# A four-layer graph and expert network on one core: value products behind the table products, scatters at a lag of seven, a maximum by halving, and half of a product ahead of the messages

## What was changed

The value products of the first layer are made after its tables, and the slots of weights are ordered to suit; the last two slices of Ww load once the nodes are turned. The scatters run seven tiles behind the gathers instead of twelve. The maximum halves 3,072 columns by pairs down to 24 and reduces those. In the second layer the products of the node features with the upper half of W3 are made between the first and the second block of attribute products, kept in SBUF (known) with the bias, and added at the end to those of the sums. The first eight source gathers go before the destination additions, and in the first round the messages stand before the attribute products.

```diff
@@ -43,7 +43,7 @@
 SE = P
 RING = 8
 RING0 = 6
-LATE0 = 12
+LATE0 = 7
 PAIRS = ET // 2
 
 RING1 = 3 * SUB
@@ -236,7 +236,9 @@
         holdf = hold[:, :, :].rearrange("p a b -> p (a b)")
         cp2 = holdf[:, 2048:2048 + 2 * NODES].rearrange("p (a n) -> p a n", a=2)
         cpl = holdf[:, 2816:2816 + 2 * NODES].rearrange("p (t n) -> p t n", t=NT)
+        known = node_rows1[:, 0, :, :].rearrange("p t n -> p (t n)").rearrange("p (m n) -> p m n", m=KT)
         qsum = sb("qsum", [P, 2, 12])
+        rowmax = holdf[:, 0:NODES * HEADS // 2]
 
         qT = hold[:, :, :].rearrange("p a b -> p (a b)")[:, 0:3072].rearrange("p (a c n) -> p a c n", a=2, c=3)
 
@@ -344,11 +346,12 @@
             return base, *before
 
         W = {}
+        for k in range(6):
+            W["ww", k] = stream(a["L0_gnn_Ww"][k * P:(k + 1) * P, :].unsqueeze(1), 1, (table_g, 6 if k < 4 else 12))
+
+        plan.append("late_weights")
         for c in range(2):
             W["wv", c] = stream(node_rows(a["L0_gnn_Wv"], c), 2, (value_g, NT))
-        for k in range(6):
-            W["ww", k] = stream(a["L0_gnn_Ww"][k * P:(k + 1) * P, :].unsqueeze(1), 1, (table_g, 6 if k < 4 else 12))
-
         late_ww = {6: hold[:, 0, 0:SW], 7: hold[:, 2, 0:SW]}
         f0, f0_before, f0_base = reserve(6, EXPERTS, (down_g, UP1))
 
@@ -359,8 +362,11 @@
         for c in range(2):
             W["w2", c] = stream(node_rows(a["L1_gnn_W2"], c), 2, (agg_g, NT))
         plan.append("edges1")
-        for c in range(4):
-            W["w3", c] = stream(node_rows(a["L1_gnn_W3"], c), 2, (mish_g, ET + KT))
+        for c in range(2):
+            W["w3", c] = stream(node_rows(a["L1_gnn_W3"], c), 2, (mish_g, KT))
+        plan.append("messages1")
+        for c in range(2, 4):
+            W["w3", c] = stream(node_rows(a["L1_gnn_W3"], c), 2, (mish_g, ET + 2 * KT))
         for c in range(2):
             W["w4", c] = stream(node_rows(a["L1_gnn_W4"], c), 2, (node_g, NT))
         plan.append("ffn1")
@@ -411,7 +417,7 @@
 
         def message_at(kind, b, s):
 
-            return SUB * b + s + 1 if kind == "m" else ET + s + 1
+            return KT + {"m": SUB * b, "u": ET}[kind] + s + 1
 
         def mish_place(kind, b, s):
 
@@ -435,9 +441,12 @@
             for dst, name in ((srcc, "src_c"), (dstc, "dst_c"), (typc, "typ_c"), (ewc, "ew_c")):
                 sp.dma_start(dst[:, :], a[name]).then_inc(edges_loaded, 16)
 
-            def layer0():
+            def late_weights():
+                sp.wait_ge(turned, KT)
                 for k, slot in late_ww.items():
                     sp.dma_start(slot, a["L0_gnn_Ww"][k * P:(k + 1) * P, :]).then_inc(x_loaded, 16)
+
+            def layer0():
                 for w in range(2):
                     for t in range(NT):
                         sp.wait_ge(tab_sum, 2 * (w * NT + t) + 2)
@@ -472,16 +481,22 @@
                 for half in range(2):
                     sp.dma_start(attr[half * 64:half * 64 + 64, :], a["L1_gnn_W1"][2 * DIM:2 * DIM + 64, :]).then_inc(at_loaded, 16)
 
-                def load_attr(b):
-                    sp.wait_ge(at_lo, b + 1)
-                    for half in range(2):
-                        sp.dma_start(attr[half * 64:half * 64 + 64, :], a["attrT"][:, b * BLK:(b + 1) * BLK]).then_inc(at_loaded, 16)
-
-                for w in range(2):
-                    load_attr(w)
-                    for t in range(NT):
-                        sp.wait_ge(tab_sum, 12 + w * NT + t + 1)
-                        sp.dma_start(rows1[w][t * P:(t + 1) * P, :], node_rows1[:, w, t, :]).then_inc(rows0_written[w], 16)
+                load_attr(0)
+                write_rows(0)
+
+            def load_attr(b):
+                sp.wait_ge(at_lo, b + 1)
+                for half in range(2):
+                    sp.dma_start(attr[half * 64:half * 64 + 64, :], a["attrT"][:, b * BLK:(b + 1) * BLK]).then_inc(at_loaded, 16)
+
+            def write_rows(w):
+                for t in range(NT):
+                    sp.wait_ge(tab_sum, 12 + w * NT + t + 1)
+                    sp.dma_start(rows1[w][t * P:(t + 1) * P, :], node_rows1[:, w, t, :]).then_inc(rows0_written[w], 16)
+
+            def messages1():
+                load_attr(1)
+                write_rows(1)
                 for b in range(2, NB):
                     load_attr(b)
 
@@ -533,7 +548,7 @@
                         sp.wait_ge(expert3_g, i * (2 * NT) + NT * (v - 1))
                         load(i * 2 + v, v)
 
-            parts = {"layer0": layer0, "edges1": edges1, "ffn1": ffn1, "ffn2": ffn2, "ffn3": ffn3}
+            parts = {"late_weights": late_weights, "layer0": layer0, "edges1": edges1, "messages1": messages1, "ffn1": ffn1, "ffn2": ffn2, "ffn3": ffn3}
             for item in plan:
                 if isinstance(item, str):
                     parts[item]()
@@ -618,13 +633,15 @@
                                         compute_op=ALU.add).then_inc(gathered[slot], 16)
 
             pool.wait_ge(rows0_written[0], 32 * NT)
-            for n in range(ET + BEHIND1):
+            for n in range(2 * SUB):
+                gather_sources(n)
+            pool.wait_ge(rows0_written[1], 32 * NT)
+            for n in range(2 * SUB - BEHIND1):
+                add_destinations(n)
+            for n in range(2 * SUB, ET + BEHIND1):
                 if n < ET:
                     gather_sources(n)
-                if n == BEHIND1:
-                    pool.wait_ge(rows0_written[1], 32 * NT)
-                if n >= BEHIND1:
-                    add_destinations(n - BEHIND1)
+                add_destinations(n - BEHIND1)
 
             deviations(1)
             def signs(j, i):
@@ -821,13 +838,13 @@
                     act.wait_ge(m_used, SUB * (b - 1) + s + 1)
                 act.activation(mh[:, s, :], mz[:, s, :], ACT.Copy).then_inc(msg_hi, 1)
 
-            attr_high(0)
-            attr_high(1)
+            for q in range(3):
+                attr_high(q)
             for i in range(-2, NB):
                 nc.scalar.preload_act_table_set("sigmoid_and_others")
                 mish_angles(z_and_m_tiles(i))
-                if i + 4 <= NB:
-                    attr_high(i + 4)
+                if i + 5 <= NB:
+                    attr_high(i + 5)
                 nc.scalar.preload_act_table_set("trig_and_small")
                 for tile in m_tiles(i):
                     mish_weight(tile)
@@ -1012,8 +1029,6 @@
                     if after is not None:
                         after(t)
 
-            values(0, 0, "L0_gnn_bv")
-            dve.wait_ge(small_loaded, 16 * N_SMALL)
             for g in range(12):
                 w, r = divmod(g, 6)
                 t, c = divmod(r, 2)
@@ -1025,6 +1040,8 @@
                     dve.tensor_tensor(dst, bank[g % 4][:, :], rows[:, 1 + c, :], ALU.add).then_inc(tab_sum, 1)
                 else:
                     dve.tensor_copy(dst, bank[g % 4][:, :]).then_inc(tab_sum, 1)
+            values(0, 0, "L0_gnn_bv")
+            dve.wait_ge(small_loaded, 16 * N_SMALL)
 
             def leaky(e):
 
@@ -1069,7 +1086,12 @@
 
             for t in range(NT):
                 dve.wait_ge(big_loaded[t], 16)
-                step(dve.tensor_reduce(mneg[:, t, :], big[:, t, :].rearrange("p (n h) -> p h n", h=HEADS), AX.X, ALU.max))
+                width = NODES * HEADS // 2
+                step(dve.tensor_tensor(rowmax[:, 0:width], big[:, t, 0:width], big[:, t, width:2 * width], ALU.max))
+                while width > 3 * HEADS:
+                    width //= 2
+                    step(dve.tensor_tensor(rowmax[:, 0:width], rowmax[:, 0:width], rowmax[:, width:2 * width], ALU.max))
+                step(dve.tensor_reduce(mneg[:, t, :], rowmax[:, 0:width].rearrange("p (n h) -> p h n", h=HEADS), AX.X, ALU.max))
                 step(dve.tensor_scalar(mneg[:, t, :], mneg[:, t, :], -1e30, -1.0, ALU.max, ALU.mult), max_r)
 
             def turned_weights(h):
@@ -1318,8 +1340,13 @@
                         dve.wait_ge(msg_lo, SUB * (b - 1) + s + 1)
                     ins = dve.tensor_tensor(mz[:, s, :], bank[s][:, :], row(1, "L1_gnn_b2"), ALU.add)
                 else:
-                    ins = dve.tensor_scalar(mz[:, s, 0:NODES], bank[s][:, 0:NODES], b3c[:, s:s + 1], None, ALU.add)
+                    ins = dve.tensor_tensor(mz[:, s, 0:NODES], bank[s][:, 0:NODES], known[:, s, :], ALU.add)
                 ins.then_inc(m_in, 1)
+
+            def known_part(m):
+
+                dve.wait_ge(mish_g, m + 1)
+                dve.tensor_scalar(known[:, m, :], bank[m][:, 0:NODES], b3c[:, m:m + 1], None, ALU.add).then_inc(m_in, 1)
 
             def mish_out(tile):
 
@@ -1339,10 +1366,19 @@
             for w in range(2):
                 for t in range(NT):
                     table_row(w * NT + t)
-                if w == 0:
-                    attr_low(1)
-            for i in range(-2, NB + 1):
-                z_in, z_out, m_now = i + 2 < NB, 0 <= i + 1 < NB, 0 <= i < NB
+                attr_low(1 + w)
```

(48 more changed lines are left out.)

## What the kernel has to compute

```python
# layer 0, graph: attention over node pairs that have an edge
xn = layernorm(x); v = xn @ Wv + bv
z = leaky_relu(xn[src] @ Ww[:512] + xn[dst] @ Ww[512:] + bw)       # 1024 wide
logit = per_head(z) @ Wa + ba                                      # 8 heads
table[src, dst, :] = logit                                         # 384 x 384 x 8, NONE elsewhere
w = exp(table - max(table, axis=dst)); y = elu((w / w.sum()) @ v)
x = x + layernorm(y + xn) * gamma + beta
# layer 0, feed-forward: 8 experts, 2 of them for each node
# layer 1, graph: messages over the edges
h = mish(xn[src] @ W1[:512] + xn[dst] @ W1[512:1024] + edge_attr @ W1[1024:] + b1)
m = mish(h @ W2 + b2)
agg = segment_sum(m, dst, 384)
u = mish(concat([xn, agg]) @ W3 + b3) @ W4 + b4
x = x + layernorm(u + xn) * gamma + beta
# then a ternary gated feed-forward, and layers 2 and 3
```

## Where the time went without the edit

| what | value |
|---|---|
| median of three runs | 1831.21 us |
| profiled execution, its own time / its span | 1830.75 us / 1829.0 us |
| mean granted TensorE clock | 0.88 |
| busy: PE, DVE, ACT, POOL | 80%, 47%, 31%, 22% of the span |
| edge loop of the first layer (100 to 300 us), PE busy per 50 us | 45.90, 42.25, 38.23, 35.54 us |
| 300 to 350 us: PE busy, granted clock | 4.50 us, 0.50 |
| second layer, 750 to 800 us: PE busy, granted clock | 24.64 us, 0.69 |
| second layer, 850 to 1000 us: PE busy per 50 us | 49.18, 49.20, 47.88 us |
| L1034, DVE addition of 128x1024 float32 | 1217 ns |
| first message product of the second layer starts at | 788.99 us |

### Profiler output for the unedited kernel

One profiled execution on the slowest core, in us unless ns is written; L12 is line 12 of the kernel. 1 busy time (PEld: TensorE's weight loads), 2 busy tenths in 40 slices (PEclk: granted clock), 3 DMA queues, 4 the chain that ended last, 5 costly groups with the idle time before them and its releaser, 6 DMA issues.

```text
span 1829.0 us, 18027 instructions
## 1 busy us (share of the span) xinstructions
PE 1465.0 (80%) x5877; PEld 916.7 (50%) x5878; DVE 866.7 (47%) x1772; ACT 569.0 (31%) x1208; POOL 402.6 (22%) x330
## 2 busy tenths in 40 slices
PE   6798774448889997579999985688594979997699
PEld 3354432446666665235555552454274644874244
DVE  2377652564122112256666645774694322662332
ACT  1055431411111111267777732452131210431010
POOL 1377663000000000453445000232000000730000
PEclk9899986567999999779999998899655899998899
DMA  8487761411667433563446001222001245630122
GB/s 282 175 290 227 228 199 51 169 29 53 214 219 262 145 102 116 135 140 76 96 100 156 1 23 52 70 69 86 0 1 34 71 165 168 200 86 23 46 69 86
DMA packets 116168, 215.60 MB, mean 118 GB/s; under 512 B 13296, under 2 KB 55920, under 8 KB 115328
## 3 DMA queue, kind: packets, MB, share of 16 engines
q1 hardware_dynamic: 77760, 112.31, 18.1%
q0 software_dynamic: 29952, 88.30, 17.6%
q10 hardware_dynamic: 8384, 14.07, 2.5%
HBM read 201.08 MB, written 13.57 MB: 117 GB/s over the span
## 4 chain that ended last, share of the span: by engine, by line
PE 59%; DVE 16%; issue 10%; DMA 7%; POOL 4%; ACT 4%; DVEq 0%; POOLq 0%; ACTq 0%; SPq 0%
PE bank L1639 21%; PE bank L1891 8%; PE bank L2149 5%; PE bank L2107 5%; DMA pair_logits<-logit,pair 4%; PE bank L1904 4%; PE bank L1691 2%; PE bank L1801 2%; PE bank L1925 2%; PE bank L1847 1%; DVE work L1329 1%; PE bank L1622 1%; POOL edge_rows L586 1%; PE bank L1739 1%; POOL big L633 1%
## 5 line engine op out<-in xcount | busy, mean ns | idle before, releaser
L574 POOL TENSOR_TENSOR rstd<-varp,half 128x3 f32<-128x3 f32 x12 | 12.5, 1044 | 875.7 <-DVE varp L987 589.4
L1639 PE MATMUL bank<-wring,hold 128*128 128x512 f32 x384 | 176.7, 606 | 7.4 <-DVE hold L1304 7.4
L1639 PE MATMUL bank<-wring,xT 128*128 128x512 f32 x288 | 130.8, 614 | 3.1 <-ACT xT L670 3.1
L1639 PEld LDWEIGHTS bank<-wring,hold 128*128 128x128 f32 x384 | 73.6, 194 | 89.0 <-issue 74.2
L710 ACT ACTIVATE leak<-bank 128x512 f32<-128x512 f32 x96 | 52.1, 594 | 162.2 <-PE bank L1792 162.2
L1622 PE MATMUL bank<-ident,xn 128*128 128x128 f32 x96 | 22.5, 425 | 99.4 <-DVE xn L990 99.4
L1249 DVE SCALAR_TENSOR_TENSOR big<-bank,b1e,big 128x128 f32<-128x128 f32 (+1 forms) x64 | 24.5, 384 | 155.6 <-ACT big L759 155.6
L1792 PE MATMUL bank<-ident,edge_rows 128*128 128x128 f32 x384 | 56.2, 293 | 48.0 <-DVE edge_rows L1036 47.9
L1801 PE MATMUL bank<-leak,wsel 128*8 128x256 f32 x384 | 94.0, 401 | 0.4 <-DVE logit L1052 0.4
L1639 PEld LDWEIGHTS bank<-wring,xT 128*128 128x128 f32 x288 | 56.4, 197 | 74.9 <-issue 70.3
L2149 PE MATMUL bank<-wring,xT 128*128 128x512 f32 x192 | 87.5, 602 | 0.0
(11 more groups left out here) (323 smaller groups left out, 3246.0 us busy)
## 6 DMA issues: line engine op xcount, KB each, us to landing
wring<-in_L_ffn_W SPq DMA_DIRECT2D x64, 512.0 KB, 4.8
more<-in_L_ffn_W SPq DMA_DIRECT2D x48, 512.0 KB, 5.6
wring<-in_L_ffn_experts SPq DMA_DIRECT2D x16, 512.0 KB, 4.4
wring<-in_L_gnn_W SPq DMA_DIRECT2D x12, 512.0 KB, 5.9
pair_logits<-big ACTq DMA_DIRECT2D x3, 1536.0 KB, 9.0
big<-pair_logits SPq DMA_DIRECT2D x3, 1536.0 KB, 10.1
wring<-in_L_gnn_W_rel SPq DMA_DIRECT2D x8, 512.0 KB, 5.2
wring<-in_L_gnn_W_ffn SPq DMA_DIRECT2D x8, 512.0 KB, 4.7
```

The source lines that it names most:

```text
L1639: last = pe.matmul(out, lhs(k), rhs(k), start=(k == 0), stop=(k == n - 1))
```

## Timing with the edit

Run time stayed within half a per cent, up by 0.44%.

The changed kernel took 1833.19 us (median of 17 runs, 1826.12 to 1844.04), the kernel before 1826.32 us (median of 17, 1819.09 to 1832.20). The ratio is 1.0044, 95% interval 1.0028 to 1.0060: slower by 0.4%, little but outside the interval of no change, where 1801 us was forecast. The profiled execution spans 1829.7 us against 1829.0 us. Two equal spans hide large changes of opposite sign.

A forecast was written before the change was run, and what follows sets the result against it. The prediction held that TensorE or a DMA ends most waits and that TensorE bounds the second layer's loop. Its gains, 9.5 + 3 + 2.4 + 10.5 + 6 = 31 us, gave 1800 us; it forecast 1801 us, between 1787 and 1816.

The forecast's parts named there:

- TensorE was taken to bound the loop: Second layer's message loop: TensorE bounds it, given as the reason for estimating only 6 us from messages starting earlier.
- The early start of the messages: Second layer: destination additions without source gathers between them and no wait for the third attribute block start messages earlier, 6 us.
- Half of W3: Second layer: 32 records of 0.33 us leave the path behind the messages for time when TensorE idled 17.93 us, 10.5 us.
- The first layer: First layer's three terms: values behind the tables 9.5 us, scatters at lag seven 3 us, three halved maxima 2.4 us.
- The values behind the tables: Start of first layer: value products, 10.3 us, fit TensorE's 10.46 us idle time after the tables; gain 9.5 us.
- The three maxima: First layer: halving takes 4.9 us per tile instead of 5.64, saving 2.4 us for three.
- The scatters: First layer's edge loop: first scatter 12.5 us earlier, less 9.6 us for five more at the slower spacing; gain 3 us.
- The rival: Edge loop: scatters wait for logits their own gathers feed, 2.5 us for each of 20 pairs, 1853 us; slower overall 0.03.

## Looking back

### Why the prediction was wrong

**The main cause.** The second layer's loop works off one block of four edge tiles per round. The change has ScalarE copy attribute block i + 5 in round i, one block further ahead than before. There is only one raw buffer for these blocks, and VectorE frees it, by subtracting ScalarE's copy from the raw block i + 4, as nearly its last work in the same round. So in each round the subtraction, a load of 2.77 us, and the copy follow one another, and the sine of the messages waits behind the copy. The round's chain grows by 2.45 us (5.39 instead of 2.94 us from the last message input to the sine table), and the product of the next round takes 5.15 instead of 3.70 us, at a granted clock of 0.71 instead of 1.00, after TensorE had idled 2.86 instead of 0.39 us. A round takes 27.5 us or more instead of 23.7. From the first round's sine table to the ninth's, behind which there is nothing left to copy, 221.9 instead of 192.5 us pass: 29.4 us lost. The kernel before with this look-ahead alone took 1859.89 us, ratio 1.0169 (1.0145 to 1.0192), 32 us more by the medians. The changed kernel with nothing but the subtraction moved to the start of the round took 1807.9 us, ratio 0.9885 (0.9847 to 0.9923), on the other side of the kernel before.

The Trainium skill, page "Trainium Kernel Development and Optimization", section Best Practices, asks to "double-buffer for performance". This case agrees: in the kernel before, where the one buffer's refill had a whole round, ScalarE waited for it in no round, only 4.1 us ahead of the loop. In the changed kernel, where the refill stands between two steps of one round, ScalarE waited in each of eight rounds, 2.3 to 3.5 us each. The Trainium skill, page "DMA: Bandwidth & Descriptors", section "Anatomy of one DMA", gives about 2.0 us as the fixed part of a DMA on GpSimd's path. The load here went by SyncE's queue, so no run tests that figure; it stands on the chain with a measured 2.77 us.

**The step that failed: TensorE was taken to bound the loop, and ScalarE's longer look-ahead was put at nothing.** The forecast had no term for the loop's length; TensorE had been busy 98% of it (49.2 of 50 us). But of a round of 23.7 us the chain of the kernel before spent 15.7 on TensorE (839.79 to 855.47 us); at the round's end it ran through VectorE and ScalarE (copy, table load, sine), while TensorE filled the time with one-hot products. So the loop had no slack for a wait on ScalarE, and what was put at nothing cost 29.4 us. The changed index in ScalarE's loop was in the diff and was not followed to the semaphore that it waits for.

**The early start of the messages (6 us forecast).** The first product of a message started 6 us earlier beyond the first layer's lead (26.05 less 20.06 us), as forecast, though not to the microsecond: counted from the second layer's first load it started at 59.5 to 62.5 us in the three profiles with the new order and at 63.5 to 66.7 us in the three with the old. In the changed kernel it was worth nothing: from that load to the sine of the first messages 89.6 instead of 86.3 us passed. Since all four messages went ahead of the attribute products of the next block, VectorE, working in order, stood 14.53 us for the first of those before it read any message. With the buffer freed early and the attribute products put back between the messages, the stretch from the second layer's first load to the turn of its sums shrank from 372.9 to 363.1 us, though the totals, 1807.9 and 1798.07 us, have overlapping intervals. The sine of the first messages then came 80.9 us behind the load, 5.4 us sooner than in the kernel before, though the half of W3 stands in this stretch. The earlier start of an engine was counted as a gain without asking who consumes its results next.

**Half of W3 (10.5 us forecast).** The move was right, and one pair of profiles understates it. From the turn of the summed messages to GpSimd's next power, in the layer norm that follows, the changed kernel took 47.3 instead of 53.2 us, 5.9 of the 10.5. The half that stayed took 12.71 us for 32 records (granted clock 0.83) where 32 records had taken 10.45 (clock 1.00), and W4 13.61 instead of 12.04 us (0.77 instead of 0.88). But with the whole of W3 behind the loop this stretch took 53.2, 56.1 and 58.0 us in three profiles, and with half of it 47.3, 42.9 and 43.0: the means differ by 11.3 us, about the forecast. What sets the clock there from one profile to the next stays open.

**The first layer (9.5 + 3 + 2.4 = 15 us forecast).** The sum was near, its terms were not, so that it came near is in part luck. With these parts alone the kernel took 1808.72 us, ratio 0.9881 (0.9852 to 0.9910), 19 us less by the medians. The values behind the tables gave 5.9 us instead of 9.5. The first product waited 2.95 us for weights, but that was not what was missing: GpSimd's first gather from the second table still went 9.2 us earlier (66.06 instead of 75.23 us). VectorE's first edge addition followed this gather by 7.5 us instead of 4.2, since its last value addition, which needs the last value product, stood ahead in program order; that is read from the rows, no run had the other order. The three maxima gave 2.8 us (forecast 2.4, though 5.64 less 4.9 us three times is 2.2).

The scatters gave more than the 3 us forecast. The first went at 91.43 instead of 110.61 us, 13.3 us earlier beyond the lead of the start. Five more of them ran beside gathers, where they stood (280.55 - 91.43) / 40 = 4.73 us apart, and seven remained behind, 3.06 us apart; that cost (189.12 + 21.43) - (170.48 + 35.37) = 4.7 us where 9.6 were feared, and 8.6 us were left. That difference is from one pair of profiles: from the first scatter to the last it took 202.0 and 205.9 us in two profiles with the old first layer and 208.1 to 215.4 us in four with the new one, so the cost may as well be 2 or 13 us. The last scatter went at 316.5 and 311.6 us in the two, and between 298.1 and 305.2 us in the four. These three terms are 17.3 of the 20.1 us by which the changed kernel leads at the second layer's first load; the rest came behind the maxima, in code that the change leaves alone, and its cause is open. The rival, a scatter that waits for its own logits each time, did not come: GpSimd waited for logits 9.2 us in 3 cases, before 6.2 us in 4.

**Put together.** The changed kernel gained 20.1 us in the first layer and 5.9 behind the loop, and lost 32.0 us between the second layer's first load and the end of its messages. Without the round trip and the late consumer it took 1798.07 us, near the 1801 us forecast for a kernel whose loop keeps its pace. Its rounds still took 24.6 instead of 23.7 us, which the larger gain in the first layer made up for, so the nearness is in part chance.

### What to carry to other kernels

When a diff moves an index of look-ahead, follow the buffer once around: who fills it, who frees it, and in which round. A look-ahead of one more with the same number of buffers can turn slack into a wait; here a load of 2.77 us in a round of 23.7 cost 3.8 us per round, and more in some. A loop in which TensorE is busy 98% isn't therefore bound by it: read the chain of waits through one round's end before counting the loop as fixed. And a result that comes early is worth something only if its reader, which works in program order, isn't standing before something later.

### What the runs showed of the hardware

A wait of 2.5 us more on TensorE cost about 1.5 us again, since the granted clock of the next stretch was 0.71 (between its two levels of 1.2 and 2.4 GHz, 0.50 and 1.00) and eight records took 5.15 instead of 3.70 us. In the next round it was 0.54 over 6.7 us, and the same product took 6.73 us (at 880.78 us, behind an idle time of 3.01 us); one round later, behind the same 3.01 us, it took 5.40 us (at 909.91 us). Behind an idle time of 0.37 to 0.48 us the product took 3.70 us, in the kernel before and in the one with the subtraction moved. So nearly equal waits cost different amounts, and the rounds took from 27.5 to 29.1 us from one sine table to the next.
